# VectorE's order in the attention step: squares and maxima of a chunk set apart

**Profiler page.** One profiled execution on the slowest core, in us unless ns is written; L12 is line 12 of the kernel. 1 busy time (PEld: TensorE's weight loads), 2 busy tenths in 40 slices (PEclk: granted clock), 3 DMA queues, 4 the chain that ended last, 5 costly groups with the idle time before them and its releaser, 6 DMA issues.

```text
span 993.1 us, 16477 instructions
## 1 busy us (share of the span) xinstructions
PE 652.4 (66%) x5210; PEld 518.4 (52%) x5210; DVE 779.4 (78%) x2356; ACT 591.4 (60%) x868; POOL 563.5 (57%) x969
## 2 busy tenths in 40 slices
PE   2540257887877877977887877879935404866750
PEld 1320035765755755756755756758834304866750
DVE  5798899999999999999999999997657401656661
ACT  3541887787687787787697687785352101443441
POOL 3340366766766667667657667534243277677653
PEclk9885568988988988979978989989975555978885
DMA  8130021121112111112112112104000026344400
GB/s 264 55 68 18 0 35 30 23 43 22 23 28 38 23 30 36 22 22 44 22 23 44 23 22 43 22 2 111 1 1 1 28 107 244 102 134 134 126 19 12
DMA packets 88069, 50.78 MB, mean 51 GB/s; under 512 B 69403, under 2 KB 82078, under 8 KB 87984
## 3 DMA queue, kind: packets, MB, share of 16 engines
q1 hardware_dynamic: 81968, 32.82, 15.0%
q0 software_dynamic: 6016, 16.92, 5.1%
HBM read 21.12 MB, written 12.35 MB: 34 GB/s over the span
## 4 chain that ended last, share of the span: by engine, by line
DVE 40%; PE 23%; issue 12%; POOL 10%; ACT 10%; DMA 2%; DVEq 1%; SPq 0%; POOLq 0%; ACTq 0%
DVE za L1434 12%; PE yps L815 8%; DVE za L1441 7%; DVE zb L1412 5%; PE tra L793 4%; DVE za L1448 4%; POOL rows_d L634 3%; ACT za L1152 3%; POOL out_x L648 3%; PE tra L788 2%; ACT zb L1155 2%; POOL zb L654 2%; PE score L714 1%; ACT pt L1125 1%; POOL var L654 1%
## 5 line engine op out<-in xcount | busy, mean ns | idle before, releaser
L1434 DVE SCALAR_TENSOR_TENSOR za<-za,acb 128x256 f32<-128x256 f32 (+1 forms) x512 | 209.9, 474 | 2.9 <-ACT za L1118 2.9
L815 PE MATMUL yps<-pt,vone 128*72 128x128 f32 x1536 | 195.9, 283 | 0.0
L815 PEld LDWEIGHTS yps<-pt,vone 128*72 128x72 f32 x1536 | 178.3, 149 | 6.0 <-issue 3.2
L734 PE MATMUL score<-opd 32*128 32x128 f16 (+1 forms) x1024 | 86.6, 272 | 143.2 <-DVE mxs L1441 85.2
L1441 DVE CUSTOM_DVE_ANT_0 za<-score,za 128x256 f32<-128x256 f32 (+1 forms) x512 | 150.1, 353 | 21.8 <-DVE za L1434 20.1
L553 POOL CAST mterm<-mxs 128x4 bf16<-128x4 f32 (+1 forms) x96 | 49.2, 513 | 167.4 <-DVE mxs L1441 158.2
L793 PE MATMUL tra<-ident,za 128*128 128x128 f32 x768 | 135.8, 307 | 0.0
L734 PEld LDWEIGHTS score<-opd 32*128 32x128 f16 x1024 | 31.5, 97 | 196.2 <-DVE mxs L1441 98.1
L1125 ACT ACTIVATE pt<-tra 128x512 f32<-128x512 f32 x192 | 106.1, 595 | 19.3 <-PE tra L793 17.0
L1412 DVE TENSOR_SCALAR zb<-score 128x1024 f32<-128x1024 f32 x96 | 113.2, 1217 | 5.1 <-PE score L734 5.1
L793 PEld LDWEIGHTS tra<-ident,za 128*128 128x128 f32 x768 | 104.0, 161 | 3.0
(11 more groups left out here) (213 smaller groups left out, 1252.2 us busy)
## 6 DMA issues: line engine op xcount, KB each, us to landing
rows_d<-za SPq DMA_DIRECT2D x1, 5280.0 KB, 21.3
za<-rows_d SPq DMA_DIRECT2D x10, 528.0 KB, 3.9
za<-in_w,zb POOLq DMA_INDIRECT x40, 3.9
out_x<-zb,za POOLq DMA_INDIRECT x40, 2.3
xin<-in_x SPq DMA_DIRECT2D x1, 512.0 KB, 4.7
opd<-stk SPq DMA_TRANSPOSE x32, 4.3
rows_d<-big,zb POOLq DMA_INDIRECT x32, 2.4
big<-in_wo SPq DMA_DIRECT2D x1, 256.0 KB
```

Source lines behind the costliest of these rows:

```text
L734: last = nc.tensor.matmul(bank2[:, col:col + width], opd[32 * r:32 * r + 32, par, kind, 0, tt, g, :], opd[32 * r:32 * r + 32, par, kind, 1 ...
L815: last = nc.tensor.matmul(yps[0:YW, col:col + P], vflat[:, par, t, first:first + YW], pt[:, k % 4, n * P:(n + 1) * P], start=(k == 0 and n ...
L1434: last = V.scalar_tensor_tensor(v, v, acb[:, par, tt * H + h:tt * H + h + 1], v, ALU.mult, ALU.mult)
```

**Starting point.**

- median of three runs: 996.2 us (994.93 to 997.45)
- the profiled execution: its time, its span: 994.85 us, 993.1 us
- VectorE (DVE) busy: 779.4 us, 78% of the span
- TensorE (PE) matmuls busy: 652.4 us, 66%
- ScalarE (ACT) busy: 591.4 us, 60%
- GpSimd (POOL) busy: 563.5 us, 57%
- 337 to 374 us, about one step: DVE, PE, ACT, POOL busy: 35.65, 30.23, 29.31, 24.91 us of 37.00
- mean granted clock of TensorE, whole span: 0.816
- squares, L1434 (x512): 209.9 us
- scores and maxima, L1441 (x512): 150.1 us
- floors, L1412 (x96): 113.2 us, 1.217 us each
- sums of roots on VectorE, L1448 (x64): 97.4 us; shortest 1.214, median 1.220, longest 2.203 us

**Computes.**

```python
x.shape == (16, 256, 128)          # B, T, C; H = 16 heads, D = 8
q_hyp, k_hyp = _expmap0(qn), _expmap0(kn)
inner = -einsum(q_hyp[..., :1], k_hyp[..., :1]) + einsum(q_hyp[..., 1:], k_hyp[..., 1:])
mdot = jnp.maximum(-inner, 1.0 + 1e-06)                      # the floor
dist = jnp.arccosh(mdot)                                     # two roots, their sum, a logarithm
scores_hyper = -(dist * dist) / curv_k                       # the squares
scores = (1.0 - alpha) * scores_euclid + alpha * scores_hyper
scores = jnp.where(causal[None, None], scores, -jnp.inf)
attn = jax.nn.softmax(scores, axis=-1) * spike_mask          # needs each row's maximum
y = jnp.einsum('bhts,bhsd->bhtd', attn, v)
```

**Change tried.** In the steps that have both kinds of work, `mix` is split into `square` and `score_of`, and VectorE's order is written out. Between a chunk's squares and its maxima there now stands the floor of another chunk (chunks 0, 1 and 2) or a sum of roots (3, 4 and 5). The sums of roots move behind squares 3, 4 and 5, and the last one stands behind the last maxima, ahead of `normalise`. The order in which the two score banks are used is unchanged, as are the streams of the other engines. Steps 0 and 16 keep their order.

```diff
--- before.py
+++ after.py
@@ -1424,7 +1424,7 @@
                 V.tensor_tensor(yatt[:, ds(b * TB, TB), :].rearrange("p t (h d) -> p (t h) d", d=D), yv[:, :, 0:D],
                                 rin[:, :].unsqueeze(2).broadcast_to([P, TB * H, D]), ALU.mult).then_inc(y_ok, 1)
 
-            def mix(b, par, c, bank2):
+            def square(b, par, c):
 
                 tt = CHUNKS[c][0]
                 dve.wait_ge(l_ok, b * NC_ + c + 1)
@@ -1433,6 +1433,10 @@
                     v = za[:, par, c, col:col + width]
                     last = V.scalar_tensor_tensor(v, v, acb[:, par, tt * H + h:tt * H + h + 1], v, ALU.mult, ALU.mult)
                 last.then_inc(x_ok, 1)
+
+            def score_of(b, par, c, bank2):
+
+                tt = CHUNKS[c][0]
                 dve.wait_ge(x_ok, b * NC_ + c + 1)
                 dve.wait_ge(e_ps, b * NC_ + c + 1)
                 dve.sem_inc(seen)
@@ -1462,15 +1466,49 @@
 
             def step(s, par, has_prev=True, has_two=True, work=True, build=True):
 
-                sums = {8: (0,), 9: (1,), 10: (2,), 11: (3,)} if has_prev and work else {}
+                b, bpar = s - 1, 1 - par
+                if has_prev and work:
+
+                    banks = {user: score[pos % 2] for pos, user in enumerate(items(True, True))}
+
+                    def low(c):
+                        floor(s, c, banks["floor", c], True)
+
+                    def top(c):
+                        score_of(b, bpar, c, banks["mix", c])
+
+                    low(0)
+                    square(b, bpar, 0)
+                    low(1)
+                    top(0)
+                    low(2)
+                    square(b, bpar, 1)
+                    low(3)
+                    top(1)
+                    low(4)
+                    square(b, bpar, 2)
+                    low(5)
+                    top(2)
+                    square(b, bpar, 3)
+                    add_roots(s, par, 0)
+                    top(3)
+                    square(b, bpar, 4)
+                    add_roots(s, par, 1)
+                    top(4)
+                    square(b, bpar, 5)
+                    add_roots(s, par, 2)
+                    top(5)
+                    add_roots(s, par, 3)
+                    if has_two:
+                        normalise(s - 2)
+                    return
                 for pos, (kind, c) in enumerate(items(has_prev, work)):
-                    for n in sums.get(pos, ()):
-                        add_roots(s, par, n)
                     if kind == "floor":
                         floor(s, c, score[pos % 2], has_prev)
                     else:
-                        mix(s - 1, 1 - par, c, score[pos % 2])
-                    if has_two and (pos == 11 or (not work and pos == 3)):
+                        square(b, bpar, c)
+                        score_of(b, bpar, c, score[pos % 2])
+                    if not work and pos == 3:
                         normalise(s - 2)
                     if not work and pos in (2, 4, 5):
                         project_y((2, 4, 5).index(pos), bldf)
@@ -1478,7 +1516,7 @@
                     for n in range(3, NC_):
                         project_y(n, bldf)
                     normalise(s - 1)
-                if work and not sums:
+                if work:
                     for n in range(ZV):
                         add_roots(s, par, n)
```

**Forecast.** VectorE sets the pace, busy about 35 us of every 37. Of 1.7 us a step won, 0.7 is taken off, leaving 1.0, about 14 in all: 996.2 - 14 = 982 us, 8 times in 10 between 972 and 992.

**Outcome.** Change in run time: +1.9%.

After the change the kernel takes 1014.7 us (median of four runs, 1013.9 to 1017.1) against 995.6 us beside it: a ratio of 1.0193, 95% interval 1.0169 to 1.0217. It is slower by about 19 us. The profiled execution has a span of 1013.4 us, against 993.1.

A forecast was written before the change was run, and what follows sets the result against it.

The forecast's parts named there:

- the gain itself: Between a chunk's squares and maxima: 0.21 us of wait and 0.08 us of lost overlap go, 26 us at most.
- VectorE's durations were taken as fixed: In the 15 changed attention steps: the change adds no work, and up to 1.7 us a step is won.
- the way to a kernel of 1005 us: Later sums of roots meet GpSimd's, delay ScalarE's logarithms; TensorE late by 2 us a step more than won; slower: chance 0.08.
- TensorE's lateness: At the third chunk's scores, queued behind later transposes and products: they may be some 0.6 us late.
- the late sixth floor: Sixth floor ends about 1 us later in the step; ScalarE starts its tail, which feeds TensorE, no earlier.
- The 0.7 us a step: Taken off the 1.7 us a step for the late sixth floor and the third chunk's scores; leaves 1.0 us.
- four of six floors: In VectorE's new order, four of six floors now stand behind squares, so something is given back.

**Why the prediction was wrong.**

The forecast was 982 us (972 to 992), faster; the kernel takes 1014.7 us and is slower by 1.9%. The change acts in 15 steps of the attention. In each, VectorE takes the floors of six chunks out of TensorE's score banks and makes the squares and the maxima of six others, the chunks counted from 0; VectorE and GpSimd add the roots.

**The main cause.** The new order lost on two things that no wait of the old kernel showed, and together they outweighed the gain: VectorE's squares now run while GpSimd adds roots, and TensorE is late for chunk 2's maxima. The squares rose by 43.8 us, from 209.9 to 253.7, and VectorE's own sums of roots fell by 19.8, net +24 us. VectorE's waits for TensorE ahead of maxima rose from 1.7 to 29.6 us, +28; 22.8 us of them stand ahead of chunk 2. With GpSimd's sums of roots cut to one column (most of each sum left out), the new order took 982.0 us, 33 us less; with TensorE making chunk 2's scores before chunk 3's products with the values, it took 992.6 us, 22 us less. Either alone is enough to bring it below the 994.3 us of the kernel before, the second by only 0.25%.

The two gains overlap. With both edits the kernel took 980.1 us: beside the narrow sums, TensorE's new order was worth 2 us and not 22 (4 us by the ratios to the kernel before, with intervals that overlap), and beside TensorE's new order, the narrow sums were worth 12 us (15 by the ratios) and not 33. So some 20 us are lost only when both causes act together, and can't be given to one of them alone.

**What was right: the gain itself.** The forecast took 0.21 us of wait and 0.08 us of overlap for 90 chunks, 26 us. The wait fell from 19.7 to 0.6 us. The overlap came too: VectorE's groups grew by 43.8 (squares) - 19.8 (sums) + 3.0 (floors) - 0.8 (maxima) = 26.2 us, its busy time by 17.0. With the meeting with GpSimd taken out, the new order is 1.4% faster than the kernel before and beats the old order with the same narrow sums (992.2 us) by 1.0%. That this kernel took 982.0 us, the very number of the forecast, is chance: it does less work than the kernel that was forecast, and VectorE waited 31.3 us for TensorE in it.

**The step that failed first: VectorE's durations were taken as fixed.** The sum priced each operation as in the old order, with no reason given. The meeting with GpSimd was named, but only for the sums of roots, as the way to a kernel of 1005 us, through ScalarE. It was the other way: the sums got free of it (median and longest near 1.22 us, where the longest had been 2.20), and the squares got into it, longest 1.995 us against 1.325 before. The old page already held the sign: the sums of roots had a mean of 1.525 us beside a median of 1.220, so some of VectorE's operations got longer where they stood. In the step shown of the old order 1.6 us of GpSimd's 2.36 us lay under maxima, which kept their 0.42 us; in the new one squares lie on 1.4 us of it, twice a step. A smaller part, 9 us in chunk 1, is not due to these sums: 7 of them stay with the sums cut to one column, and with the floors moved alone, where chunk 1's squares lie over GpSimd's work on the operands of a later batch, they are 20. The page "SBUF — State Buffer" of the Trainium skill says, under "Who interferes with whom", that a VectorE instruction with two SBUF inputs contends with a GpSimd instruction that reads SBUF, and, under "Summary: rules for kernel authors", that the second of them to issue is blocked until the first has finished. The trace agrees: a square that started in the middle of a GpSimd sum ended 0.29 us after it, at 1.72 us instead of 0.47, as 30 of 31 such squares did, and the maxima, with one input in PSUM, kept 0.42 us.

**The second step: TensorE's lateness was sized at 0.6 us for the third chunk's scores (chunk 2).** The place was right, the size was not: 2.1 us in the step that was looked at, 22.8 us over 14 steps. From the end of the fourth floor TensorE worked 7.6 us through its list before the scores were there. One item of the list, chunk 3's products with the values, took 1.97 us in the old trace and 2.98 us in the new. The granted clock goes with it: 0.50 (1.2 GHz) from 444 to 448 us and 0.65 on average from 448 to 451, where the old trace had 1.00 (2.4 GHz) at that item. TensorE had stood idle for 2.6 us shortly ahead, waiting for the late fourth floor; in the old order it had idled for 3.0 us and 1.55 us in the same part of the step, but the clock was back at full when this item began. What part of the 2.1 us the clock makes was not tested; with TensorE's list reordered the waits fell to 1.3 us in all. A lower clock alone is not the cause: with the floors moved alone the mean granted clock was 0.797, as after the change (0.796), and the kernel took 996.0 us.

**The step that was over-weighted: the late sixth floor.** The 0.7 us a step were taken off in part for it: ScalarE would start its tail no earlier, and TensorE, fed by that tail, would be late for floors. ScalarE's waits for floors rose only from 8.4 to 11.7 us, and VectorE's waits for TensorE at floors went from 5.1 us to none. The prediction also had the reordering wrong: it let four of six floors stand behind squares, but three moved there (the second, fourth and sixth); the third and fifth stand behind the same squares and maxima as before.

**The way to a slower kernel that was named.** The sums of roots, later in the step, were to hold up ScalarE's logarithms and through them TensorE. Half of it came: ScalarE waited 84.0 us for these sums, and in the step that was looked at this made TensorE 0.92 us late for chunk 0's maxima; 6.7 us of the 29.6 stand there. With TensorE's order changed 51.9 us of ScalarE's wait remained and VectorE waited 1.3 us for TensorE, so chunk 2's waits do not come from it; whether all of the 6.7 us do is open. Its price does not follow from its own condition either: 2 us more than is won, in each of 15 steps, is a loss of 30 us and a time of about 1026 us, not 1005.

**Why the two halves of the change looked harmless.** With the floors moved alone the kernel took 996.0 us, with the sums of roots moved alone 999.3, ratios of 1.001 and 1.005. VectorE's waits for TensorE ahead of maxima were 1.0 and 8.3 us there, against 29.6 with both. The long wait seems to need both: floors held back by squares, and no sum of roots ahead of chunk 2's maxima to cover it.

**What stays open.** With both causes taken away the kernel took 980.1 us, not the 955 to 968 expected of it; TensorE then has the largest share of the chain of waits (37%), and VectorE waits 28.9 us for it, now ahead of chunk 0's maxima and the first floor. In the old order with narrow sums, at 992.2 us, it waits 19.0 us for TensorE at floors, where it had waited 5.1. Which part of TensorE's work binds in these two was not isolated.

**What to carry to other kernels.**

When an order is changed on an engine that is always busy, the durations are not constants: check, for each operation that moves, what GpSimd is doing at its new place, and let operations like the maxima here, with one input in PSUM, lie over GpSimd's long ones. A group of equal shapes whose mean is well above its median (here 1.525 against 1.220 us) can be a sign that such meetings already happen. And a gain of 0.3 us a chunk is only there if the engine that feeds the next operation has that slack: follow its list of work from the moment its bank comes free, since one group of products standing wrong in that list was worth 22 us here. It was worth 2 to 4 us once the squares were short again: what one repair gains is read with the other cause in place and without it.

**What the runs showed of the hardware.**

Two engines did not slow each other in proportion; the end of the slowed instruction followed the end of the other engine's. VectorE's square took 1.72 us instead of 0.47 under GpSimd's sum, and 30 of the 31 squares that started under such a sum ended 0.28 to 0.29 us after it. In the kernel before, VectorE's 30 sums of roots that started under GpSimd's ended 1.08 to 1.09 us after it. GpSimd's own sum of 128x1024 took 2.36 us in every case (2.339 to 2.369 us over its 32 executions in the kernel before).

GpSimd pays too: its 128x4 subtraction took 1.47 us instead of 0.20 to 0.33 under VectorE's sum. All 24 such long subtractions ended 0.06 us after VectorE's sum of roots. By its record each had started 0.18 to 0.20 us ahead of that sum, under the square before it, and it did not get its turn between the two. By "Who interferes with whom" in "SBUF — State Buffer" of the Trainium skill, the order of issue and not the shape decides who blocks. The squares agree: GpSimd's sum had started first. The subtraction agrees only if one counts from the square, which had started 0.20 us before it; counted from the sum of roots it does not, and recorded spans on GpSimd are too rough to settle it.

The price also depends on what is there to pay it: leaving out the same sums on GpSimd gained 33 us in the new order, and 4 us in the old, where TensorE took up what was freed.
